# Two decays of a scan moved between two norms on ScalarE, and the experts' first layer issued one sample ahead on TensorE

## The chip, the cores and the metric

The kernel runs on one core of a Trainium2 chip. The metric is the device time of one execution in microseconds (us). The engines run side by side, each through its own list of instructions in order, and meet only at semaphores: TensorE (PE in the rows, PEld its weight loads), VectorE (DVE), ScalarE (ACT), GpSimd (POOL) and SyncE (SP), whose queue issues nearly all of the DMAs.

## The reference, cut to what matters

Eight samples of 800 tokens (T=32 by J=25) and 128 channels go through three parts:

```python
x = x + mamba(group_norm(x))          # 256 inner channels, 16 states, a scan over T
t = t + attention(layer_norm(t))      # 8 heads, 800 x 800 scores for each sample
t = t + experts(layer_norm(t))        # 2 of 8 experts for a sample
# inside mamba, for every inner channel d and state s:
dA  = exp(dt[t, d] * A[d, s])
h_t = dA_t * h_(t-1) + dt * xc * B    # y_t = sum over s of h_t * C
# inside experts, for the sample's two experts e, weighted:
y = gelu(f @ W1[e] + b1[e]) @ W2[e] + b2[e]
out = layer_norm(sum_e w_e * y_e + f) * gamma + beta, added to t
```

Which two experts a sample takes follows from the mean over its tokens and from the routing of all eight samples together. So no expert can start before the last sample is through attention.

## The kernel before, in words

**The turns.** `turns` writes nine turns out in full. In a turn `steps(n, m, f)` does the attention of sample n, the scan of sample m and the group norm of sample f, with n = m - 1 and f = m + 1; then `front(n, m, f)` ends attention of n (output projection, second layer norm), ends the scan part of m (output projection, first layer norm) and begins f (input projections, convolution, dt). The next turn's steps then scan f.

**The scan.** There are 32 steps for a sample. Step i takes ScalarE's `dA = exp(dt_rep * a)` (L851), VectorE's product `dbu` in PSUM (L1138) and VectorE's scan into `hst` (L1145), and then GpSimd's product with C (L733). `dA` and `hst` have two buffers each. `dt_rep[gi]` holds dt of 32 channels, each on four partitions; it comes from DRAM (L540), as four transfers that SP issues in `front`, each followed by one of `u_rep` (L546). `dt_in[gi]` counts their landings. A step with i of 2 or more waits for the scan two steps before it.

**The end of front on ScalarE.** `exp_and_ln(1)` (L795, L797) for sample f, then the second norm of n, `norm_apply(norm2, ...)` (eight activations of 100x128, L777), then the first norm of m, `norm_apply(norm1, ...)` (eight more, L777) once GpSimd has given its factors (`ln1_std`, L691), then the copy `fT` (L837). The steps of the next turn begin with dA of step 0 (L851), the copy `lnT` (L859), dA of step 1, and the copies of q and k (L862, L865).

**Who waits for them.** TensorE transposes the normed tokens in `hst` (L1277, `ln1T_up`). ScalarE copies the result to `lnT`, TensorE multiplies it to q and k (L1283 through `over_spans`), and VectorE splits them into bf16 parts (`low_parts`, L1122 to L1124). VectorE's first two scans write into `hst`, so they wait for `ln1T_up` too.

**The experts' stage.** It is a loop of four iterations with two samples each (z = 0, 1), each engine with its own. SP loads a sample's `fT_e`, two `w1_e` and two `b1_e` (semaphore `e_w1_in[z]`), then w2, b2 and f. TensorE does layer one in four products of 128x800 (L1535, in the rows L1283, banks 0 to 3 in turn), ScalarE takes gelu of each (L906, `h_ready`) and scales w2 (L910), TensorE does layer two (64 matmuls, L1542, banks 4 and 5 or 6 and 7). VectorE adds it to f (L1257), takes the statistics (L934 to L944), GpSimd the power -0.5 (L681), VectorE applies the norm (L948) and gamma (L1263), and prepares b2 and f of the next sample (L1252, L1253, L1255). GpSimd adds beta and the residual and sends the result out (L749, L753, L755). At the end of an iteration GpSimd waits for both samples' output to have landed (L757).

Of the kernel before, what the change touches and what calls it, by code (L numbers as in the profile page):

```python
# [32 lines left out]
def mamba_attention_moe(nc, x, w_in_t, conv_w, conv_b, w_xp_t, w_dt_t, b_dt, a_log, d_skip, w_out_t,  # L33
# [4 lines left out]
    ACT = mybir.ActivationFunctionType  # L38
# [3 lines left out]
    B, T, J, C = x.shape  # L42
    TOK = T * J
    P = 128
# [9 lines left out]
    FC = F // P  # L54
    TOPK = 2
    TT = 100
    NT = TOK // TT
# [3 lines left out]
    BANK = 512  # L61
# [11 lines left out]
    NG = P // DG  # L73
# [6 lines left out]
    with ctx:  # L80
# [23 lines left out]
        a_sb = sb("a_sb", [P, NC_ * NG, NSG])  # L104
# [35 lines left out]
        dt_rep = sb("dt_rep", [P, NG, TOK])  # L140
        u_rep = sb("u_rep", [P, NG, TOK])
        dA = sb("dA", [P, 2, TOK])
# [58 lines left out]
        w1_e = pair(conv_acc, TOPK * F, k=TOPK, f=F)  # L201
        w2_e = pair(dt_sb, TOPK * F, k=TOPK, a=FC, c=C)
        w2_s = pair(xc, TOPK * F, k=TOPK, a=FC, c=C)
        lnf_tok = over(dt_rep, NT * C, rows=TT, k=NT, c=C)
        fT_e = [u_rep[:, z, :] for z in range(2)]
        hidden = [[t[:, i, :] for t in tiles for i in range(2)] for tiles in ((dA, hst), (z_act, sp_e))]
# [14 lines left out]
        PS = ctx.enter_context(nc.psum_tensor("PS", [P, 8 * BANK], f32))  # L221
# [41 lines left out]
        a_ready = sem("a_ready")  # L263
# [35 lines left out]
        def step(i):  # L299

            rnd, gi = divmod(i, NG)
            ck, sg = divmod(rnd, NSG)
            return ck, sg, gi, rnd
# [4 lines left out]
        dt_in = [sig(f"dt_in{k}", 16 * NC_) for k in range(NG)]  # L308
# [3 lines left out]
        dA_ready = sig("dA_ready", NSTEP)  # L312
        scan_done = sig("scan_done", NSTEP)
# [75 lines left out]
        e_w1_in = sigs("e_w1_in", 16 * (2 * TOPK + 1))  # L389
# [3 lines left out]
        e_w2_scaled = freeings("e_w2_scaled")  # L393
# [367 lines left out]
        def _(act):  # L761
# [13 lines left out]
            def norm_apply(tiles, src, dst):  # L775
                for k in range(NT):
                    last = nc.scalar.activation(dst[:, k, :], src[:, k, :], ACT.Identity, scale=tiles["r"][:, 1, k:k + 1],  # L777
                                                bias=tiles["r"][:, 0, k:k + 1])
                return last

            def front(n, m, f):
                def silu_x(ck):

                    if m is not None:
                        act.wait_ge(y_ready[ck].sem, y_ready[ck].at(m, 1))
                    act.wait_ge(conv_done.sem, conv_done.at(f, ck + 1))
                    nc.scalar.activation(in_jt(xc[:, ck, :]), by_tj(sp_e[:, ck, :]), ACT.Silu).then_inc(silu_done.sem, 1)

                def silu_z(ck):
                    act.wait_ge(xz_up.sem, xz_up.at(f, (2, NC_ + 2)[ck]))  # L790
                    nc.scalar.activation(in_jt(z_act[:, ck, :]), by_tj(wide(2 * (1 - ck))), ACT.Silu).then_inc(silu_done.sem, 1)

                def exp_and_ln(ck):
                    act.wait_ge(dt_abs.sem, dt_abs.at(f, ck + 1))
                    nc.scalar.activation(sp_e[:, ck, :], sp_e[:, ck, :], ACT.Exp, scale=-1.0).then_inc(sp_exp.sem, 1)  # L795
                    act.wait_ge(sp_exp.sem, sp_exp.at(f, ck + 1))
                    nc.scalar.activation(sp_l[:, ck, :], sp_e[:, ck, :], ACT.Ln, bias=1.0).then_inc(sp_ln.sem, 1)  # L797

                def absolute(ck):
                    act.wait_ge(dt_up.sem, dt_up.at(f, ck + 1))  # L800
                    nc.scalar.activation(sp_e[:, ck, :], wide(2 * (1 - ck)), ACT.Abs, bias=b_dt_sb[:, ck:ck + 1]).then_inc(dt_abs.sem, 1)

                if n is not None:
                    act.wait_ge(oT_up.sem, oT_up.at(n, 1))
                    nc.scalar.copy(oT[:, :].rearrange("p (a t) -> p a t", a=2), halves(4)).then_inc(oT_ready.sem, 1)
                if f is not None:
                    silu_x(0)
                    silu_z(0)
                if n is not None:
                    act.wait_ge(proj_up.sem, proj_up.at(n, 1))  # L810
                    nc.scalar.activation(oT[:, :], wide(6), ACT.Relu, bias=proj_b_sb[:, 0:1]).then_inc(att_ready.sem, 1)
                if f is not None:
                    silu_x(1)
                    silu_z(1)
                    act.wait_ge(xd_up.sem, xd_up.at(f, 1))
                    nc.scalar.copy(xd[:, :], wide(2)).then_inc(xd_ready.sem, 1)
                    absolute(0)
                    exp_and_ln(0)
                if m is not None:
                    act.wait_ge(out_up.sem, out_up.at(m, 1))  # L820
                    for k in range(NT):
                        last = nc.scalar.activation(sq[:, k, :], tokens(4)[:, k, :], ACT.Square, accum_out=rms_v[:, 0, k:k + 1])
                    last.then_inc(rms_sq.sem, 1)
                if f is not None:
                    absolute(1)
                    act.wait_ge(dt_abs.sem, dt_abs.at(f, 2))
                    nc.scalar.activation(dt_sb[:, 1, :], wide(0), ACT.Relu, bias=b_dt_sb[:, 1:2]).then_inc(dt_relu1.sem, 1)
                    exp_and_ln(1)
                if n is not None:
                    act.wait_ge(ln2_std.sem, ln2_std.at(n, 1))  # L830
                    norm_apply(norm2, t2, f_tok).then_inc(ln2_ready.sem, 1)
                if m is not None:
                    act.wait_ge(ln1_std.sem, ln1_std.at(m, 1))
                    norm_apply(norm1, t1, ln1_tok).then_inc(ln1_ready.sem, 1)
                if n is not None:
                    act.wait_ge(fT_up.sem, fT_up.at(n, 1))
                    nc.scalar.activation(fT.rearrange("p (a t) -> p a t", a=2), halves(4), ACT.Copy,  # L837
                                         accum_out=x_mean[:, n:n + 1]).then_inc(fT_ready.sem, 1)
                if m is None and f is not None:
                    act.wait_ge(a_ready, 1)  # L840

            def steps(n, m, f):
                for i in range(NSTEP):
                    if m is not None:

                        ck, sg, gi, rnd = step(i)
                        if sg == 0:
                            act.wait_ge(dt_in[gi].sem, dt_in[gi].at(m, 16 * (ck + 1)))
                        if i >= 2:
                            act.wait_ge(scan_done.sem, scan_done.at(m, i - 1))  # L850
                        nc.scalar.activation(dA[:, i % 2, :].rearrange("p (j t) -> p j t", t=T)[:, :, 1:T],  # L851
                                             dt_rep[:, gi, :].rearrange("p (j t) -> p j t", t=T)[:, :, 1:T],
                                             ACT.Exp, scale=a_sb[:, ck * NG + gi, sg:sg + 1]).then_inc(dA_ready.sem, 1)
                    if n is not None:
                        if i == 0:
                            act.wait_ge(ln1T_up.sem, ln1T_up.at(n, 1))
# [413 lines left out]
        def _(pe):  # L1270
# [9 lines left out]
            def over_spans(b, lhsT, rhs, start=True, stop=True):  # L1280

                for at, width in SPANS:
                    last = nc.tensor.matmul(PS[:, b * BANK + at:b * BANK + at + width], lhsT, rhs[:, at:at + width],  # L1283
                                            start=start, stop=stop)
                return last
# [239 lines left out]
            pe.wait_ge(w_all_ready, 1)  # L1525


            with nc.tensor.Fori(0, B // 2) as n:
                for z in range(2):
                    pe.wait_ge(e_w1_in[z].sem, e_w1_in[z].at(n, e_w1_in[z].per_turn))  # L1530
                    for i in range(TOPK * FC):
                        k, fc = divmod(i, FC)
                        if i >= 2:
                            pe.wait_ge(h_ready[z].sem, h_ready[z].at(n, i - 1))
                        over_spans(2 * (i % 2), w1_e[z][:, k, fc * P:(fc + 1) * P], fT_e[z]).then_inc(h_up[z].sem, 1)  # L1535
                    pe.wait_ge(h_ready[z].sem, h_ready[z].at(n, TOPK * FC))
                    pe.wait_ge(e_w2_scaled[z].sem, e_w2_scaled[z].at(n, 1))
                    pe.wait_ge(res_read[z].sem, res_read[z].at(n, 0))
                    for kt in range(NT):
                        o = (4 + 2 * z) * BANK + kt * C  # L1540
                        for i in range(TOPK * FC):
                            last = nc.tensor.matmul(PS[0:TT, o:o + C], hidden[z][i][:, kt * TT:(kt + 1) * TT], w2_s[z][:, i // FC, i % FC, :],  # L1542
                                                    start=(i == 0), stop=(i == TOPK * FC - 1))
                    last.then_inc(y_e_up[z].sem, 1)


# [32 lines left out]
```

## Time and profile before

| what | value |
|---|---|
| median of three executions | 1883.69 us (1883.29 to 1889.07) |
| the profiled execution, its own time | 1883.54 us |
| its span, first to last instruction | 1881.9 us |
| mean granted TensorE clock | 0.82 of full speed |
| one turn, first norm to first norm | 196.4 to 198.0 us |
| experts' stage, first layer one to the end | 1730.4 to 1881.9 us |

The span is 1.6 us shorter than the execution's own time. In a row of a timeline the first number is the start in us from the start of the span, the second is the duration of the group, `x8` says how many instructions are merged, and the brackets tell how long the engine sat idle before it and what ended that. A row of DMA issues ends with KB for each and the time in us from the start of the issue to the landing.

### The profile page before, as it was taken

Reading aid. Unit: us, or ns where it says so; the run is one execution under the profiler, and the core shown is the slowest. Engines: PE = TensorE matmul, PEld = TensorE weight load, DVE = VectorE, ACT = ScalarE, POOL = GpSimd, SP = SyncE. Lnnn points to the kernel's source line nnn. Section 1 sums busy time; section 2 is a strip of 40 time slices with the busy share of each in tenths; the row PEclk is TensorE's granted clock in tenths of the full one; section 3 lists DMA queues with packets and bytes.
Section 4 is the critical chain, followed back from the end, with each engine's and each line's share of the span. In section 5 each row is a group of like instructions: output and inputs, shape, how many; then the busy total and the mean of one; then the engine's idle time right before and its main releaser. Section 6 shows DMA issues by size and latency. Waiting matters only on the chain. (4 is left out here: it accounts for less than half of the span.)

```text
span 1881.9 us, 21900 instructions
## 1 busy us (share of the span) xinstructions
PE 1193.2 (63%) x7072; PEld 518.3 (28%) x7072; DVE 1426.9 (76%) x2371; ACT 1085.5 (58%) x1985; POOL 629.3 (33%) x364
## 2 busy tenths in 40 slices
PE   4115377855785478638873788377846773883883
PEld 2002132232223222313232323232222222322773
DVE  4796888878887887889878888888878873602685
ACT  3333557674777378636864676657675762672330
POOL 2363325423351335231533153325422441000344
PEclk9556688977897789868995889679977896897997
DMA  2430633055304631271217140733054303102551
GB/s 58 153 135 11 196 66 123 19 192 99 115 27 156 135 106 36 102 188 44 98 38 219 35 131 13 222 66 124 18 194 88 123 20 85 22 1 81 151 135 47
DMA packets 88344, 182.13 MB, mean 97 GB/s; under 512 B 15442, under 2 KB 42894, under 8 KB 88238
## 3 DMA queue, kind: packets, MB, share of 16 engines
q1 hardware_dynamic: 85950, 174.27, 32.4%
q0 software_dynamic: 1408, 3.29, 0.7%
q10 hardware_dynamic: 880, 3.28, 0.6%
q8 instruction: 52, 0.85, 0.2%
q14 instruction: 54, 0.44, 0.1%
HBM read 143.61 MB, written 36.86 MB: 96 GB/s over the span
## 5 line engine op out<-in xcount | busy, mean ns | idle before, releaser
L1145 DVE TENSOR_TENSOR_SCAN hst<-dA,PS 128x800 f32<-128x800 f32 x256 | 466.1, 1821 | 115.1 <-ACT dA L851 95.1
L887 ACT ACTIVATE probs<-PS 128x400 f32<-128x400 f32 x800 | 341.8, 524 | 101.5 <-PE PS L1448 100.5
L851 ACT ACTIVATE dA<-dt_rep,a_sb 128x775 f32<-128x775 f32 x256 | 242.7, 951 | 172.4 <-DVE hst L1145 168.0
L1448 PE MATMUL PS<-q_stack,k_stack 99*128 99x400 bf16 (+1 forms) x896 | 234.4, 355 | 89.4 <-ACT probs L887 47.3
L877 ACT ACTIVATE probs<-PS 128x400 f32<-128x400 f32 x400 | 201.7, 504 | 137.2 <-PE PS L1415 115.3
L1138 DVE TENSOR_TENSOR PS<-u_rep,b_rep 128x800 f32<-128x800 f32 x256 | 267.7, 1046 | 16.4 <-DMA u_rep<-u_dram 5.7
L733 POOL TENSOR_TENSOR dt_sb<-hst,c_rep 128x800 f32<-128x800 f32 x88 | 165.5, 1881 | 340.4 <-DVE PS L1138 340.4
L1172 DVE CUSTOM_DVE_ANT_0 probs<-PS,probs 128x400 f32<-128x400 f32 x400 | 219.2, 573 | 45.7 <-issue 18.7
L733 POOL TENSOR_TENSOR sp_l<-hst,c_rep 128x800 f32<-128x800 f32 x88 | 165.6, 1881 | 153.9 <-DVE PS L1138 134.2
L1433 PE MATMUL PS<-probs,v_ext 128*32 128x400 f32 (+1 forms) x1792 | 200.6, 525 | 14.5 <-DVE o_raw L1193 8.9
L1414 PE MATMUL PS<-k_stack,q_stack 96*128 96x400 bf16 (+1 forms) x448 | 143.9, 357 | 97.1 <-DVE k_neg L1167 97.1
L681 POOL TENSOR_TENSOR norm_r<-norm_r,neg_half 100x8 f32<-100x8 f32 x24 | 49.3, 2053 | 360.0 <-DVE norm_r L944 345.0
L1448 PEld LDWEIGHTS PS<-q_stack,k_stack 99*128 99x128 bf16 (+1 forms) x896 | 66.5, 97 | 338.6 <-ACT probs L887 243.1
L1295 PE MATMUL PS<-dt_sb,fold 128*32 128x512 f32 (+1 forms) x352 | 124.0, 595 | 50.3 <-POOL lnT L733 28.0
L1420 PE MATMUL PS<-k_stack,q_stack 96*128 96x400 bf16 (+1 forms) x448 | 143.2, 356 | 9.5 <-DVE q_max L1172 8.9
L1415 PE MATMUL PS<-k_neg,q_stack 96*128 96x400 bf16 (+1 forms) x448 | 143.4, 355 | 0.0
L733 POOL TENSOR_TENSOR lnT<-hst,c_rep 128x800 f32<-128x800 f32 x40 | 75.8, 1896 | 197.1 <-DVE PS L1138 197.1
L1295 PE MATMUL PS<-sp_l,fold 128*32 128x512 f32 (+1 forms) x352 | 124.0, 595 | 0.0
L733 POOL TENSOR_TENSOR xd<-hst,c_rep 128x800 f32<-128x800 f32 x40 | 75.1, 1876 | 71.5 <-DVE PS L1138 71.5
L1295 PE MATMUL PS<-xd,fold 128*32 128x512 f32 (+1 forms) x160 | 84.0, 661 | 19.7 <-POOL sp_l L733 19.7
L1295 PE MATMUL PS<-lnT,fold 128*32 128x512 f32 (+1 forms) x160 | 84.0, 661 | 0.0
L1283 PE MATMUL PS<-xnT,w_in_sb 128*128 128x288 f32 (+1 forms) x128 | 55.8, 574 | 41.1 <-DVE sp_e L1018 24.6
(214 smaller groups left out, 1894.8 us busy)
## 6 DMA issues: line engine op xcount, KB each, us to landing
b_rep<-b_dram SPq DMA_DIRECT2D x64, 400.0 KB, 3.8
c_rep<-c_dram SPq DMA_DIRECT2D x64, 400.0 KB, 4.0
dt_rep<-dt_dram SPq DMA_DIRECT2D x64, 400.0 KB, 6.1
u_rep<-u_dram SPq DMA_DIRECT2D x64, 400.0 KB, 6.4
q_stack<-parts_dram SPq DMA_DIRECT2D x96, 100.0 KB, 5.4
k_stack<-parts_dram SPq DMA_DIRECT2D x96, 100.0 KB, 6.8
dt_dram<-dt_sb SPq DMA_DIRECT2D x16, 400.0 KB, 3.6
u_dram<-sp_l SPq DMA_DIRECT2D x16, 400.0 KB, 3.5
```

Source lines behind the costliest of these rows:

```text
L733: nc.gpsimd.tensor_tensor(g[i % NGB], hst[:, i % 2, :], c_rep[:, rnd % NBB, :], ALU.mult).then_inc(g_ready.sem, 1)
L851: nc.scalar.activation(dA[:, i % 2, :].rearrange("p (j t) -> p j t", t=T)[:, :, 1:T], dt_rep[:, gi, :].rearrange("p (j t) -> p j t", t=T)[ ...
L877: nc.scalar.activation(probs[:, k % NPROB, :], bank(5 + 2 * (k % 2), HALF), ACT.Relu).then_inc(relu_ready.sem, 1)
L887: nc.scalar.activation(probs[:, j % NPROB, :], bank(4 + j % 3, HALF), ACT.Exp, scale=ATT_SCALE).then_inc(probs_ready.sem, 1)
L1138: nc.vector.tensor_tensor(dbu, u_rep[:, gi, :], b_rep[:, k, :], ALU.mult).then_inc(dbu_ready.sem, 1)
L1145: nc.vector.tensor_tensor_scan(hst[:, i % 2, :], dA[:, i % 2, :], dbu, 0.0, ALU.mult, ALU.add).then_inc(scan_done.sem, 1)
L1172: nc.vector.tensor_tensor_reduce(probs[:, j % NPROB, :], bank(4 + 2 * (j % 2), HALF), probs[:, j % NPROB, :], 1.0, LOWEST, ALU.add, ALU.ma ...
L1295: last = nc.tensor.matmul(PS[gi * DG:(gi + 1) * DG, at:at + width], fold[:, :], g[(rnd * NG + gi) % NGB][:, at:at + width], start=(sg == 0 ...
L1414: nc.tensor.matmul(bank(5 + 2 * (k % 2), HALF)[strip], q, k_stack[0:KST, h, HALF:TOK], start=True, stop=False)
L1415: last = nc.tensor.matmul(bank(5 + 2 * (k % 2), HALF)[strip], q, k_neg[:, h, :], start=False, stop=True)
L1433: last = nc.tensor.matmul(PS[32 * q:32 * (q + 1), 7 * BANK:7 * BANK + HALF], v_ext[keys, kt, h, :], probs[keys, j % NPROB, :], start=(kt = ...
L1448: last = nc.tensor.matmul(bank(4 + j % 3, HALF)[strip], k_stack[:, h, kt * P:kt * P + strip.stop - strip.start], q_stack[:, h, q0:q0 + HAL ...
```

## The change

On ScalarE the decay of a step becomes a function `decay(m, i)`. `front` calls it for sample f and steps 0 and 1 between the second norm of n and the first norm of m; `steps` calls it from step 2 on. The wait for the constants (`a_ready`) moves ahead with it. On TensorE the loop of the experts' stage is written out for eight samples. Layer one of sample bt+1 now stands ahead of layer two of sample bt. As layer one reuses banks 0 to 3, its first two products wait for the third and the fourth gelu of the sample before. The other engines' lists stay as they are. Lines that the cut leaves out of the old loop over i are the same wait and activation, and out of `second_layer` the matmuls of layer two.

```diff
                 if n is not None:
                     act.wait_ge(ln2_std.sem, ln2_std.at(n, 1))
                     norm_apply(norm2, t2, f_tok).then_inc(ln2_ready.sem, 1)
+                if m is None and f is not None:
+                    act.wait_ge(a_ready, 1)
+                if f is not None:
+                    for i in range(2):
+                        decay(f, i)
                 if m is not None:
                     act.wait_ge(ln1_std.sem, ln1_std.at(m, 1))
                     norm_apply(norm1, t1, ln1_tok).then_inc(ln1_ready.sem, 1)
...
+            def decay(m, i):
+
+                ck, sg, gi, rnd = step(i)
+                if sg == 0:
+                    act.wait_ge(dt_in[gi].sem, dt_in[gi].at(m, 16 * (ck + 1)))
+                if i >= 2:
+                    act.wait_ge(scan_done.sem, scan_done.at(m, i - 1))
+                nc.scalar.activation(dA[:, i % 2, :].rearrange("p (j t) -> p j t", t=T)[:, :, 1:T],
+                                     dt_rep[:, gi, :].rearrange("p (j t) -> p j t", t=T)[:, :, 1:T],
+                                     ACT.Exp, scale=a_sb[:, ck * NG + gi, sg:sg + 1]).then_inc(dA_ready.sem, 1)
+
             def steps(n, m, f):
                 for i in range(NSTEP):
-                    if m is not None:
...
+                    if m is not None and i >= 2:
+                        decay(m, i)
...
+            def first_layer(bt):
+
+                n, z = divmod(bt, 2)
+                pe.wait_ge(e_w1_in[z].sem, e_w1_in[z].at(n, e_w1_in[z].per_turn))
+                for i in range(TOPK * FC):
+                    k, fc = divmod(i, FC)
+                    if i >= 2:
+                        pe.wait_ge(h_ready[z].sem, h_ready[z].at(n, i - 1))
+                    elif bt > 0:
+                        nb, zb = divmod(bt - 1, 2)
+                        pe.wait_ge(h_ready[zb].sem, h_ready[zb].at(nb, TOPK * FC - 1 + i))
+                    over_spans(2 * (i % 2), w1_e[z][:, k, fc * P:(fc + 1) * P], fT_e[z]).then_inc(h_up[z].sem, 1)
+            def second_layer(bt):
+
+                n, z = divmod(bt, 2)
+                pe.wait_ge(h_ready[z].sem, h_ready[z].at(n, TOPK * FC))
+                pe.wait_ge(e_w2_scaled[z].sem, e_w2_scaled[z].at(n, 1))
+                pe.wait_ge(res_read[z].sem, res_read[z].at(n, 0))
...
+            first_layer(0)
+            for bt in range(B):
+                if bt + 1 < B:
+                    first_layer(bt + 1)
+                second_layer(bt)
```

## Rows read from the trace of the kernel before

**Rows 1.** The page, busy time, share of the span and instructions of each engine.
```profile
PE 1193.2 (63%) x7072; PEld 518.3 (28%) x7072; DVE 1426.9 (76%) x2371; ACT 1085.5 (58%) x1985; POOL 629.3 (33%) x364
```

**Rows 2.** Timeline of ScalarE at the end of turn 1's front.
```profile
403.16 3.19 ACT L777 ACTIVATE hst<-t,norm_r 100x128 f32<-100x128 f32 x8 [2.86 <-POOL norm_r L691]
...
407.18 1.28 ACT L851 ACT_TABLE_LOAD   x1
408.47 0.94 ACT L851 ACTIVATE dA<-dt_rep,a_sb 128x775 f32<-128x775 f32 x1
409.32 0.81 ACT L859 COPY lnT<-PS 128x800 f32<-128x800 f32 x1
...
413.25 0.83 ACT L862 CAST q_part<-PS 128x800 bf16<-128x800 f32 x1 [2.29 <-PE PS L1283]
```

**Rows 3.** Timeline of TensorE there, the transposes of the normed tokens.
```profile
406.49 1.57 PE L1277 MATMUL PS<-ident,hst 100*128 100x100 f32 x8 [4.55 <-ACT hst L777]
```

**Rows 4.** Timeline of VectorE in the first steps of turn 2.
```profile
409.44 1.82 DVE L1145 TENSOR_TENSOR_SCAN hst<-dA,PS 128x800 f32<-128x800 f32 x1 [3.42 <-ACT dA L851]
...
414.24 0.96 DVE L1122 TENSOR_TENSOR part_rest<-PS,q_part 128x800 f32<-128x800 f32 x1
...
439.69 1.11 DVE L982 TENSOR_SCALAR xnT<-PS,grp 128x800 f32<-128x800 f32 x1 [0.64 <-POOL grp L681]
```

**Rows 5.** Timeline of SP, the issue of the second dt_rep for turn 2.
```profile
395.25 0.60 SPq L540 DMA_DIRECT2D dt_rep<-dt_dram  x1
```

**Rows 6.** DMA issues of the stretch 395.2 to 395.5, with the time to landing.
```profile
dt_rep<-dt_dram SPq DMA_DIRECT2D x1, 400.0 KB, 6.2
```

**Rows 7.** Timeline of the turn before it, TensorE's transposes and VectorE's first scan.
```profile
209.56 1.57 PE L1277 MATMUL PS<-ident,hst 100*128 100x100 f32 x8 [17.49 <-ACT hst L777]
211.70 1.82 DVE L1145 TENSOR_TENSOR_SCAN hst<-dA,PS 128x800 f32<-128x800 f32 x1 [2.61 <-ACT dA L851]
```

**Rows 8.** Timeline of ScalarE at the last scan, the last decays and the next norm.
```profile
1539.31 1.77 ACT L851 ACTIVATE dA<-dt_rep,a_sb 128x775 f32<-128x775 f32 x2
...
1560.41 3.18 ACT L777 ACTIVATE o_tok<-t,norm_r 100x128 f32<-100x128 f32 x8 [0.19 <-POOL norm_r L691]
```

**Rows 9.** Timeline of TensorE in the experts' stage, layer one and two in turn.
```profile
1730.42 7.34 PE L1283 MATMUL PS<-u_rep,conv_acc 128*128 128x512 f32 x16 [6.50 <-DMA b_e<-in_L_ffn_b]
1739.64 0.68 PE L1542 MATMUL PS<-xc,dA 128*100 128x128 f32 x4 [1.89 <-ACT xc L910]
...
1748.37 5.57 PE L1283 MATMUL PS<-u_rep,conv_acc 128*128 128x512 f32 x16
1755.80 0.65 PE L1542 MATMUL PS<-xc,z_act 128*100 128x128 f32 x4 [1.86 <-ACT sp_e L906]
...
1762.84 5.54 PE L1283 MATMUL PS<-u_rep,conv_acc 128*128 128x512 f32 x16
...
1793.61 5.54 PE L1283 MATMUL PS<-u_rep,conv_acc 128*128 128x512 f32 x16
```

**Rows 10.** Timeline of VectorE there, the sums with layer two.
```profile
1748.58 1.22 DVE L1257 TENSOR_TENSOR t<-probs,PS 100x1024 f32<-100x1024 f32 x1 [8.11 <-PE PS L1542]
...
1763.97 1.22 DVE L1257 TENSOR_TENSOR t<-probs,PS 100x1024 f32<-100x1024 f32 x1
...
1796.25 1.22 DVE L1257 TENSOR_TENSOR t<-probs,PS 100x1024 f32<-100x1024 f32 x1
```

**Rows 11.** Timeline of SP, the last issue for layer one of the second sample.
```profile
1735.36 0.33 SPq L642 DMA_DIRECT2D b_e<-in_L_ffn_b  x1
```

**Rows 12.** DMA issues of the stretch 1735.3 to 1735.4, with the time to landing.
```profile
b_e<-in_L_ffn_b SPq DMA_DIRECT2D x1, 1.0 KB, 4.7
```

**Rows 13.** Windows; after the busy times the granted clock, DMA share and GB/s.
```profile
1742.00:1744.00 2.00, 2.00 (x11) 2.00 (x11) 0.00 (x0) 0.00 (x0) 0.00 (x0) 0.50 1.02 278
```

**Rows 14.** Timeline of GpSimd, an iteration's last output sum and the next one's first power.
```profile
1775.51 2.35 POOL L753 TENSOR_TENSOR x_sum<-x_sum,c_rep 100x1024 f32<-100x1024 f32 x1
...
1784.74 1.67 POOL L681 TENSOR_TENSOR norm_r<-norm_r,neg_half 100x8 f32<-100x8 f32 x1 [5.06 <-DMA out<-x_sum]
```

More of the change, by code:

```diff
@@ L838, in front @@
                                          accum_out=x_mean[:, n:n + 1]).then_inc(fT_ready.sem, 1)
-                if m is None and f is not None:
-                    act.wait_ge(a_ready, 1)
+            def decay(m, i):
[7 more added lines that the diff above has]
+                                     ACT.Exp, scale=a_sb[:, ck * NG + gi, sg:sg + 1]).then_inc(dA_ready.sem, 1)
             def steps(n, m, f):
                 for i in range(NSTEP):
-                    if m is not None:
[L846 to L853, printed above, removed]
+                    if m is not None and i >= 2:
+                        decay(m, i)
                     if n is not None:
@@ L1525, in _ @@
             pe.wait_ge(w_all_ready, 1)
-            with nc.tensor.Fori(0, B // 2) as n:
-                for z in range(2):
-                    pe.wait_ge(e_w1_in[z].sem, e_w1_in[z].at(n, e_w1_in[z].per_turn))
-                    for i in range(TOPK * FC):
[L1532 to L1544, printed above, removed]
@@ new lines, in second_layer @@
+            def second_layer(bt):
[3 more added lines that the diff above has]
+                pe.wait_ge(res_read[z].sem, res_read[z].at(n, 0))
+                for kt in range(NT):
+                    o = (4 + 2 * z) * BANK + kt * C
+                    for i in range(TOPK * FC):
+                        last = nc.tensor.matmul(PS[0:TT, o:o + C], hidden[z][i][:, kt * TT:(kt + 1) * TT], w2_s[z][:, i // FC, i % FC, :],
+                                                start=(i == 0), stop=(i == TOPK * FC - 1))
+                last.then_inc(y_e_up[z].sem, 1)
```

## The prediction

> **What bounds the kernel now.** I read the page's busy times first. VectorE is busy for 76% of the span and no engine is full [rows 1], so each end of this change has to be read in its own stretch. For the norms I then read the timelines of ScalarE, TensorE and VectorE around one boundary of turns, the one at 400 to 415. ScalarE sits idle for 2.86 behind the second norm until GpSimd's factors let it start the first norm at 403.16, so the second ended at 400.30 [rows 2]. Behind that norm everything is in a row: TensorE's transposes end at 406.49 + 1.57 = 408.06 [rows 3], but ScalarE is then in the copy `fT`, a table load (407.18) and the decay of step 0 (408.47), so `lnT` is copied only at 409.32 [rows 2] and VectorE's first scan waits 3.42 and starts at 409.44, when that decay ends [rows 4]. From there VectorE's rows follow each other; up to the start of the maxima the one idle time is the 0.64 at 439.69, a wait on GpSimd that VectorE's own result starts [rows 4]. So what the first scan gains is passed on.
>
> In the experts' stage I read TensorE and VectorE side by side. TensorE waits 1.86 to 1.89 for the last gelu or the scaled w2 before each layer two [rows 9], which looks like the thing to fill. But only the first sum with layer two waits for TensorE (8.11, start 1748.58). The second starts at 1763.97, with no idle time ahead of it [rows 10], 1.1 after TensorE had turned to the next sample at 1762.84 [rows 9]. The fourth starts at 1796.25 [rows 10], and TensorE had been done at 1793.61 [rows 9], so TensorE's lead grows. Two samples take 1796.25 - 1763.97 = 32.3 on VectorE and 1793.61 - 1762.84 = 30.8 on TensorE. The stage is bound by the chain of VectorE and GpSimd with, once an iteration, GpSimd's wait for the output to land (5.06 [rows 14]). What TensorE can still move is the start of that chain.
>
> **Part one, the decays.** Two activations and one table load for exp move; nothing is added. In the gap after 400.30 come the load, 1.29 from start to start (408.47 - 407.18), and two decays. Two in a row take 1.77 [rows 8], and 0.85 is the step from one to its follower (409.32 - 408.47 [rows 2]). That would put the norm at 400.31 + 1.29 + 2 x 0.85 = 403.30 instead of 403.16, so 0.14 later. The decays also need `dt_rep`. The second one's transfer is issued at 395.25 [rows 5] and lands 6.2 later [rows 6], at 401.45. The first was issued and landed before it. The second decay wants it at 400.31 + 1.29 + 0.85 = 402.45, so there is 1.0 of slack. A norm needs no table of its own: at 1560.41 it runs after decays with no load between [rows 8], so there is no second load. SP's and GpSimd's queues issue what they did, in the same order, and nobody is passed but the norm itself.
>
> Then the transposes end at 408.06 + 0.14 = 408.20. ScalarE has only `fT` to do by then, and copies `lnT` at 408.22 instead of 409.32: 1.10 earlier. The first scan starts at 408.23 instead of 409.44: 1.21 earlier. The split of q needs both: its copy ends at 413.25 + 0.83 [rows 2] = 414.08, now 412.98, and VectorE came to it at 414.24 [rows 4], now 413.03. So the turn gains 1.1 to 1.2. I take 1.15. Six boundaries are alike (turns 1 to 6; the last turn has no f). In turn 0 there is no second norm, and ScalarE is idle for longer. There the transposes end at 211.13 and the scan starts at 211.70 [rows 7], so it gains 0.5 at most; 0.4 taken. Sum: 6 x 1.15 + 0.4 = **-7.3**. Bounds: nothing gained (0), and all of the 1.21 and 0.57 (-7.8).
>
> **Part two, the order on TensorE.** Layer two of the first sample now stands behind layer one of the second. That one needs its weights. The last of the transfers, b1 of the second expert, is issued at 1735.36 [rows 11] and lands 4.7 later [rows 12], at 1740.1. Layer one of the first sample ends at 1737.76 and its layer two started at 1739.64 [rows 9]; now TensorE idles until 1740.1. A layer one then takes 5.57 [rows 9]. Its gelus keep pace, as they do in those 5.57. Layer two took 1748.37 - 1739.64 = 8.73 the first time and 1762.84 - 1755.80 = 7.04 the second [rows 9]; in the first the granted clock stood at half for some 3 us, 1.2 of 2.4 GHz [rows 13], behind a stretch with the wait ahead of it. I keep one such stretch, since the wait ahead of 1740.1 is longer than before. The first sum then starts at 1740.1 + 5.57 + 8.73 + 0.2 (1748.58 - 1748.37) = 1754.6 instead of 1748.58: **+6.0**. Bounds: without the slow stretch +4.3, with two of them +7.7.
>
> After that everything on VectorE and GpSimd is the same chain, 6 later. Does TensorE keep ahead? The second sum wants layer two at 1763.97 + 6.0 = 1770.0. TensorE ends the first layer two at 1754.4, layer one of the third sample at 1760.0 and layer two of the second at 1767.0 (1768.7 with a slow stretch), so it is 1.3 to 3 ahead. Later ScalarE holds it: gelu of sample bt+1 stands behind ScalarE's wait for the output sum of sample bt-2 (`fin_ready`), which ends at 1775.51 + 2.35 = 1777.86 [rows 14] for the sample whose sum with layer two began at 1763.97 [rows 10], 14 behind it. Then gelu, the last two products of layer one and a layer two follow, 1 + 3 + 7 to 9, in all 25 to 27 behind it, while the sum of bt is due two samples, 32.3, behind it. So 5 are left. The eight waits of 1.9 that the order fills give nothing, because the sums did not wait for them. They were the cover; if VectorE's chain were 2 shorter a sample, they would count. The list written out costs nothing: TensorE's lists of the turns are written out as well. The residual's transfer now starts close to the output's and may hold it a little; the output's wait is 5.06 once an iteration [rows 14]. A few tenths for each of three iterations stay within the bounds.
>
> **Sum.** 1883.54 - 7.3 + 6.0 = 1882.2 for the profiled execution. The median stands 0.15 above it, so 1882.4. The change is two effects that nearly cancel.
>
> **The rivals.**
>
> *The norm comes later than the decays come earlier.* The point is 1.2: if the first norm starts that much later, the scan starts when it did. A late landing of `dt_rep` by more than its slack of 1.0 does it, or a dearer table load. Against it: six landings that lie alike, and the 1.29 at 407.18. Then part one gives nothing and the time is 1883.7 + 6.0 = 1889.7, slower. Chance 0.15. The Trainium skill has a rule here that speaks against the change: "ScalarE: Activation LUTs", What ACT_TABLE_LOAD costs, counts the load at 1283 ns and a drain of 1380 ns behind it, 2.66 us in all for each change of set. By this page the norm would start 1.5 later than before and the first scan about 0.2 later, and the whole would come to an estimated 1890 or 1891. This case's trace shows the 1283 ns, but the next activation starts 1.29 after the load, so I go by the row.
>
> *TensorE is the bound of the experts' stage after all.* Then eight waits of 1.9 go, 15 us, and with part one the time is 1883.7 - 7.3 - 15 = 1861. For it speaks only that TensorE is the busiest engine there; against it the sums that start later than TensorE is done [rows 9, 10]. Chance 0.07.
>
> *The first sum is late by less.* The stretch at half clock doesn't come, or the turns give all of their 7.8: 1883.7 - 7.8 + 4.3 = 1880.2, and some less if later turns gain in passing. Chance 0.13.
>
> *The gain of the turns is half swallowed,* because a stage later in the turn takes its time from a clock stretch or a transfer that doesn't move: 1883.7 - 3.7 + 6.0 = 1886.0. Against it: in VectorE's rows no such wait shows. Chance 0.13.
>
> **The numbers.** My forecast, 1882.4, has 0.52; its own range is 1881 to 1884.5. 0.3% is 5.7 us, about what a measurement of this kernel can tell from no change, so faster begins below 1878.0 and slower above 1889.4. Faster: the second rival and the lower end of the third and of the forecast, 0.19. Slower: most of the first rival and some of a longer output wait, 0.17. The same: 0.64. The range takes in the fourth rival and the bound of the third and reaches to the first: 1876 to 1890.
>
> **What would show it.** In the profile after: ScalarE's norm at a boundary starts 0.1 to 0.2 after GpSimd's factors with two decays ahead of it, no idle time of 2.86; the first scan waits for the transposes and not for dA; a turn takes 1.1 less. In the experts' stage the first L1542 starts near 1745.7 less the shift of 7, the first sum waits some 14 instead of 8, and from the first sum to the end the time is as before. I am wrong if a second table load shows, if the norm waits for `dt_rep`, or if later sums wait for TensorE.

## The result and the profile after

The changed kernel takes 1883.55 us in the median of 20 executions (1880.13 to 1889.75), the kernel before takes 1888.36 us on the same occasion (20 executions, 1883.15 to 1895.78). The ratio is 0.9972, 95% interval 0.9962 to 0.9983: 5.3 us faster (3.2 to 7.2), and so just inside the 0.3% that I called no change. The forecast was 1882.4 us and "the same", the time is 1.2 above it. But the forecast difference, -1.3, is too small by 4 and lies outside the measured interval. That the time was hit all the same is luck: the forecast was built on three executions, whose median of 1883.69 stands at the low end of what the kernel before does, and the two errors nearly cancel.

In microseconds a ratio below stands for itself times 1888, and intervals are 95%.

The timelines of ScalarE, VectorE and GpSimd of the changed kernel at the end of turn 1's front, where [rows 2] and [rows 4] show the kernel before:

```profile
397.63 1.28 ACT L852 ACT_TABLE_LOAD   x1
398.92 1.77 ACT L852 ACTIVATE dA<-dt_rep,a_sb 128x775 f32<-128x775 f32 x2
400.60 3.18 ACT L777 ACTIVATE hst<-t,norm_r 100x128 f32<-100x128 f32 x8
...
405.53 0.82 ACT L865 COPY lnT<-PS 128x800 f32<-128x800 f32 x1 [0.94 <-PE PS L1283]
...
405.58 1.82 DVE L1151 TENSOR_TENSOR_SCAN hst<-dA,PS 128x800 f32<-128x800 f32 x1 [2.23 <-PE PS L1283]
...
410.38 0.97 DVE L1128 TENSOR_TENSOR part_rest<-PS,q_part 128x800 f32<-128x800 f32 x1
...
399.91 0.54 POOL L691 TENSOR_TENSOR norm_r<-norm_r,norm_mv 100x8 f32<-100x8 f32 x1
```

The 2.86 of idle time ahead of the first norm are gone; a load and two decays fill them, and the norm follows with none left. It starts 0.15 behind the end of GpSimd's factors (400.60 and 399.91 + 0.54), where the forecast said 0.14. There is one table load, as before, and the first decay starts 1.29 after it. From the norm to the scan it is now 4.98 instead of 6.28, and the scan waits for the transposes and no longer for `dA`. The split of q stands 4.80 behind the scan, as before. Turn 0 goes otherwise than I wrote. There the second decay waits 2.30 for its transfer, and the norm runs behind it:

```profile
203.23 0.94 ACT L852 ACTIVATE dA<-dt_rep,a_sb 128x775 f32<-128x775 f32 x1 [2.30 <-DMA dt_rep<-dt_dram]
204.65 2.81 ACT L777 ACTIVATE hst<-t,norm_r 100x128 f32<-100x128 f32 x7 [0.48 <-POOL norm_r L691]
```

The norm still waits 0.48 for its factors, so the late transfer costs nothing there.

The timelines of TensorE, VectorE and GpSimd of the changed kernel in the experts' stage, to be read against [rows 9], [rows 10] and [rows 14] (the second layer one's wait ends with the landing of b1 of the second sample):

```profile
1723.80 7.58 PE L1289 MATMUL PS<-u_rep,conv_acc 128*128 128x512 f32 x16 [6.58 <-DMA b_e<-in_L_ffn_b]
1733.23 7.33 PE L1289 MATMUL PS<-u_rep,conv_acc 128*128 128x512 f32 x16 [1.86 <-DMA b_e<-in_L_ffn_b]
1740.41 0.60 PE L1556 MATMUL PS<-xc,dA 128*100 128x128 f32 x4
...
1747.39 5.54 PE L1289 MATMUL PS<-u_rep,conv_acc 128*128 128x512 f32 x16
...
1747.59 1.22 DVE L1263 TENSOR_TENSOR t<-probs,PS 100x1024 f32<-100x1024 f32 x1 [13.95 <-PE PS L1556]
...
1762.97 1.22 DVE L1263 TENSOR_TENSOR t<-probs,PS 100x1024 f32<-100x1024 f32 x1
...
1795.29 1.22 DVE L1263 TENSOR_TENSOR t<-probs,PS 100x1024 f32<-100x1024 f32 x1
...
1783.79 1.67 POOL L681 TENSOR_TENSOR norm_r<-norm_r,neg_half 100x8 f32<-100x8 f32 x1 [5.12 <-DMA out<-x_sum]
```

Layer two follows layer one with no wait, as the order means it to. But the first sum now stands 23.79 behind the start of the first layer one and not 18.16: 5.6 later. It waits 13.95 where it waited 8.11. The second sum comes 15.4 behind the first, as before, with no idle time ahead of it, and the fourth 32.3 behind the second, as before. So none of the waits that TensorE lost was worth anything here. Layer two took 6.98, where it had taken 8.73 [rows 9]; the stretch at half clock had come before it, in the second layer one. The windows of that execution show it (the clock is the third number from the right):

```profile
1735.00:1737.00 2.00, 2.00 (x4) 0.82 (x4) 0.00 (x0) 0.93 (x1) 0.00 (x0) 0.50 0.95 260
1737.00:1740.40 3.40, 3.40 (x10) 1.94 (x9) 0.00 (x0) 1.85 (x2) 0.00 (x0) 0.85 0.90 223
1740.40:1747.40 7.00, 7.00 (x66) 6.99 (x65) 0.00 (x0) 1.72 (x3) 0.00 (x0) 1.00 0.27 81
```

In these two profiled executions the first layer one starts 6.6 earlier (1723.80 against 1730.42) and the stage behind it is 5.9 longer. Together that is the 0.7 by which the spans differ, 1881.2 and 1881.9.

### The profile page after: what moved, and what is told of

Its sections match the earlier page's. It is cut to its first block and busy times, and to the rows that moved or that the text cites. A ratio compares the mean times of both kernels' runs of the same rounds, so it can differ in the third digit from the quotient of the medians.

```text
span 1881.2 us, 21878 instructions
## 1 busy us (share of the span) xinstructions
PE 1195.4 (64%) x7072; PEld 515.8 (27%) x7072; DVE 1427.3 (76%) x2371; ACT 1084.7 (58%) x1985; POOL 629.1 (33%) x364
## 5 line engine op out<-in xcount | busy, mean ns | idle before, releaser
L733 POOL TENSOR_TENSOR lnT<-hst,c_rep 128x800 f32<-128x800 f32 x40 | 76.1, 1903 | 196.4 <-DVE PS L1144 196.4
```

The source lines that it names most:

```text
L733: nc.gpsimd.tensor_tensor(g[i % NGB], hst[:, i % 2, :], c_rep[:, rnd % NBB, :], ALU.mult).then_inc(g_ready.sem, 1)
```

## The experiments

**The kernel before against itself** gives what can be told apart, and a second profile.

> The kernel before against itself, for its spread and a second profile of it. Every theory: no difference, ratio 1.000 within 0.2%. If executions spread by several us, as 1883 to 1896 did, its profile shows which stage differs from the first one: the turns (196.4 to 198.0 us each there), or the experts' stage (151.5 us there).

The ratio is 0.9998 (0.9981 to 1.0016), median 1887.8. Its profiled execution took 1887.73, and from turn 2 on its turns, from first scan to first scan, are all 198.0 long. In the first profiled execution turns 1 to 6 take 196.4 to 198.0, 197.4 in the mean. But the turns don't make the difference between the two: the last scan starts at 1543.61 in the first and at 1543.47 in the second. The 4.2 by which the spans differ (1881.9 and 1886.1) arise right behind it. VectorE's sum with the output projection and a window there, first of the first profile, then of the second:

```profile
1554.55 1.22 DVE L1069 TENSOR_TENSOR t<-t,PS 100x1024 f32<-100x1024 f32 x1 [2.65 <-PE PS L1361]
...
1551.00:1554.00 3.00, 1.98 (x9) 1.05 (x9) 0.90 (x1) 0.93 (x1) 0.00 (x0) 1.00 0.00 0
```

```profile
1558.73 1.22 DVE L1069 TENSOR_TENSOR t<-t,PS 100x1024 f32<-100x1024 f32 x1 [5.66 <-PE PS L1361]
...
1551.00:1554.00 3.00, 2.08 (x7) 1.26 (x6) 2.04 (x2) 0.82 (x1) 0.00 (x0) 0.50 0.00 0
```

TensorE's granted clock (third from the right) is 1.00 in the one and 0.50 in the other, that is 2.4 and 1.2 GHz, and the sum comes 10.9 and 15.3 behind the last scan.

**The decays alone.** In `front`, ahead of the first norm, and nothing in the experts' stage:

```diff
+                if f is not None:
+                    for i in range(2):
+                        decay(f, i)
                 if m is not None:
                     act.wait_ge(ln1_std.sem, ln1_std.at(m, 1))
```

> Only the two decays between the norms; TensorE's order in the experts' stage as before. Theory A (the prediction): -7.3 us against before, from 1.1 to 1.2 a turn. Theory B (the turns give more than the first scan shows, as the measured -5.3 us of the whole change would want with a late start of 6): -11 us. Theory C (the turns are right and the experts' stage costs less in the median than in its one profile): -7.3 us here and +2 us in the run with the order alone.

The ratio is 0.9951 (0.9935 to 0.9967), 9.3 faster; median 1878.22. All turns but the first take 196.1 to 196.3: against the profile above the gain of a turn is 1.7, not 1.15. Against the first profile of before it is 1.2, and between the order alone and the whole change, below, 1.5. The last scan starts 9.9 earlier than above (1533.55 against 1543.47), and the first layer one 11.6 earlier (1723.24 against 1734.80), with the clock behind the last scan in it; 1.1 are given back behind that.

To see where a turn's 1.7 come from I cut it at VectorE's `o_rec`, where front begins. The timeline of VectorE, first the kernel before, then the decays alone:

```profile
756.71 0.56 DVE L1046 RECIPROCAL o_rec<-PS 100x16 f32<-100x16 f32 x4
...
801.76 1.82 DVE L1145 TENSOR_TENSOR_SCAN hst<-dA,PS 128x800 f32<-128x800 f32 x1 [3.42 <-ACT dA L851]
...
954.68 0.57 DVE L1046 RECIPROCAL o_rec<-PS 100x16 f32<-100x16 f32 x4
```

```profile
753.62 0.57 DVE L1052 RECIPROCAL o_rec<-PS 100x16 f32<-100x16 f32 x4
...
797.50 1.82 DVE L1151 TENSOR_TENSOR_SCAN hst<-dA,PS 128x800 f32<-128x800 f32 x1 [2.24 <-PE PS L1283]
...
949.97 0.57 DVE L1052 RECIPROCAL o_rec<-PS 100x16 f32<-100x16 f32 x4
```

The front to the first scan takes 45.05 and then 43.88: 1.17, the step that I forecast at 1.1 to 1.2, and it is 1.17 to 1.20 in every turn. The rest of the turn takes 152.92 and then 152.47, another 0.45 in a part that the change doesn't touch. The windows show one thing that differs there, TensorE's granted clock (behind the busy times of the five engines come clock, DMA share and GB/s). Below them stands VectorE's scan that follows. First the kernel before, from 120.2 behind its first scan, then the decays alone, from 121.2 behind theirs, then the order alone (the run below), which has the decays where they were:

```profile
922.00:925.40 3.40, 3.33 (x13) 0.70 (x13) 2.43 (x2) 2.86 (x8) 1.12 (x1) 0.50 0.38 120
...
925.40:929.00 3.60, 3.60 (x17) 0.78 (x20) 2.65 (x3) 3.06 (x8) 1.88 (x1) 0.54 0.01 2
...
931.21 1.82 DVE L1145 TENSOR_TENSOR_SCAN hst<-dA,PS 128x800 f32<-128x800 f32 x1 [1.64 <-ACT dA L851]
```

```profile
918.70:922.00 3.30, 3.30 (x17) 0.69 (x20) 2.82 (x2) 2.78 (x8) 0.59 (x1) 0.55 0.38 115
922.00:925.40 3.40, 3.11 (x23) 0.68 (x15) 2.52 (x2) 3.06 (x7) 1.89 (x1) 1.00 0.09 8
...
926.49 1.82 DVE L1151 TENSOR_TENSOR_SCAN hst<-dA,PS 128x800 f32<-128x800 f32 x1 [0.79 <-ACT dA L852]
```

```profile
923.00:926.40 3.40, 3.40 (x17) 0.70 (x14) 1.15 (x1) 2.51 (x5) 1.88 (x1) 0.54 0.50 125
...
932.45 1.82 DVE L1145 TENSOR_TENSOR_SCAN hst<-dA,PS 128x800 f32<-128x800 f32 x1 [0.79 <-ACT dA L851]
...
843.99 0.57 DVE L1172 CUSTOM_DVE_ANT_0 probs<-PS,probs 128x400 f32<-128x400 f32 x1 [0.42 <-issue]
```

In this part of the turn the kernel before has some 7 us at 1.2 of 2.4 GHz, with the decays some 3.3, and the scan waits 0.85 less. But the length of this stretch does not make the length of the turn. The order alone has the short stretch and the short wait too, and its turn, from 803.10 to 1001.00, is still 197.9 long; so are turns of the first profile of before. There VectorE idles some 0.4 before each of five of its maxima (the last row is one of them), where the second profile has this twice. Over the whole turn the half clock adds up to 67 or 68 us in the second profile of before and to 62 to 70 with the decays. So where the 0.45 come from stays open: small waits move from one place of the turn to another, and I have no run that moves the clock alone.

**The order alone.** The change's `first_layer` and `second_layer`, and ScalarE's list as before.

```diff
+            first_layer(0)
+            for bt in range(B):
+                if bt + 1 < B:
+                    first_layer(bt + 1)
+                second_layer(bt)
```

> Only TensorE's list of the experts' stage in the new order; decays as before. Theory A: +6.0 us (first sum with layer two 23.7 instead of 18.2 us behind the start of the first layer one, as the profile of the change has it: +5.6). Theory B: +6 us. Theory C: +2 us. The rival that TensorE bounds the stage: faster by 15 us.

The ratio is 1.0053 (1.0033 to 1.0072), 10 slower (6 to 14); median 1896.78. In the trace the first sum starts 23.77 behind the first layer one (1758.48 and 1734.71), 5.9 more than the 17.87 of the kernel before in its own run, and the stage takes 158.6 against 151.3. So the trace says 5.9 at the first sum and 7.3 over the stage, and the ratio's interval takes both in. The whole change stands at -5.3 and the decays at -9.3, 4 apart.

**The whole change again**, on the same chip as the three above.

> The changed kernel once more beside the two halves on the same chip. Theory A: the sum of the halves, -7.3 + 6.0 = -1.3 us, in the interval of -5.3 only if before's executions were slow ones. Theory B: -11 + 6 = -5 us. Theory C: -7.3 + 2 = -5 us. If the halves don't add, the shift of one moves the other's clock stretches.

The ratio is 0.998 (0.9965 to 0.9995), 3.8 faster; median 1885.36. The turns take 195.9 to 196.3, as with the decays alone, and the stage 158.7, as with the order alone. In the traces the two parts add. In the times they agree with that only within their intervals: -9.3 and +10 would give +0.7, and -3.8 was measured.

**One decay instead of two** tells whether it is the decays that pay, or the norm that no longer stands between the two.

```diff
-                    for i in range(2):
+                    for i in range(1):
                         decay(f, i)
...
-                    if m is not None and i >= 2:
+                    if m is not None and i >= 1:
```

> Only the decay of step 0 stands between the norms; the decay of step 1 stays in the steps; TensorE's order as before. Theory A (the gain is what the first scan no longer waits for, less the delay of the norm): the norm starts exactly with GpSimd's factors, first scan 1.35 earlier than before instead of 1.21, a turn of 196.2 us or less, the whole as the two decays alone (-9.3 us) or up to 1 us better. Rival (the second decay's early place carries part of the gain of 1.7 us a turn): a turn of 196.8 us or more and the whole 3 us worse than the two decays alone.

The ratio is 0.9941 (0.992 to 0.9961), 11.1 faster, median 1876.54, turns 195.9 to 196.3. The timeline of ScalarE and VectorE at a boundary:

```profile
594.11 1.28 ACT L852 ACT_TABLE_LOAD   x1
595.41 0.94 ACT L852 ACTIVATE dA<-dt_rep,a_sb 128x775 f32<-128x775 f32 x1
596.97 3.19 ACT L777 ACTIVATE hst<-t,norm_r 100x128 f32<-100x128 f32 x8 [0.62 <-POOL norm_r L691]
...
601.96 1.82 DVE L1151 TENSOR_TENSOR_SCAN hst<-dA,PS 128x800 f32<-128x800 f32 x1 [2.12 <-PE PS L1283]
```

As far as the times can tell, the first decay and its table load are the whole of part one. The scan waits for the transposes as it does with two, and the norm has 0.62 to spare, so nothing is pushed late.

**The norm held later.** With both decays moved, a spare activation of 100x512 stands ahead of each first norm. It takes 0.61, half of the 1.2 that my first rival needed.

```diff
+                    act_order.after(act, 0, nc.scalar.activation(spare[:, :], t1[:, 0:4, :].rearrange("p k c -> p (k c)"), ACT.Identity))
                     norm_apply(norm1, t1, ln1_tok).then_inc(ln1_ready.sem, 1)
```

> The two decays moved, and one spare activation (100x512, about 0.6 to 0.7 us with the wait for its end) ahead of each first norm, so that everything behind it comes that much later. Its result is used nowhere. Theory L (a turn is the sum of its parts): each turn 196.3 + 0.65 = 197.0 us, the whole 5 us worse than the decays alone. Theory K (a turn falls between rhythms by where its half-clock stretches fall: 196.3 with 3.4 us of them in the scores' stage and 198.0 with 6.8 us): a turn jumps to 197.5 or 198.0 us, the whole 8 to 10 us worse than the decays alone, as slow as before though the first scan starts 0.6 us earlier behind the factors.

The ratio is 0.9973 (0.9962 to 0.9985), 5.1 faster instead of 9.3; median 1880.98. The norm of turn 1 starts 2.33 behind the first decay instead of 1.68. Six times 0.65 are 3.9, against 4.2 measured (0.4 to 8 with both intervals, from two chips, each against before on its own): the times fit a norm whose lateness is paid in full, and can't rule out half or double. In turn 1 the scan starts 4.99 behind the norm, as in the changed kernel. So the step that the rival named exists, and the change doesn't reach it. The profiled execution is the slowest of the seven, and its turns scatter (196.1 to 199.9) and fit neither of the two theories; the size rests on the times.

**TensorE's list written out, in the old order.**

```diff
-            first_layer(0)
             for bt in range(B):
-                if bt + 1 < B:
-                    first_layer(bt + 1)
+                first_layer(bt)
                 second_layer(bt)
```

> Decays as before; TensorE's loop of the experts' stage written out for eight samples in the old order. Theory A: no difference (ratio 1.000), first sum with layer two 18 us behind the start of the first layer one. Rival (writing out costs, for instance instructions fetched late): +1 to +4 us, which would explain why the order alone measured +10 instead of +6.

The ratio is 1.0003 (0.9983 to 1.0023). Writing the list out costs nothing that can be told within 4 us, and in its trace the stage takes 151.0, against 151.3 in the kernel before. So part two is the order.

**The order from the second sample on**, so that the first sum isn't held.

```diff
             first_layer(0)
-            for bt in range(B):
+            second_layer(0)
+            first_layer(1)
+            for bt in range(1, B):
```

> The changed kernel, but TensorE does layer two of the first sample before layer one of the second; from the second sample on the new order. Theory A (the order costs its late start alone, and the new order later gives nothing): first sum 18 us behind the start of the first layer one, and the whole as the decays alone, -9.3 us, at most 1 us worse for the output's wait. Rival (the new order also slows the sums that follow, by the traffic or ScalarE's queue): -6 us or worse. Rival (the order helps once its start is free): -12 us or better.

The ratio is 0.9964 (0.9947 to 0.998), 6.8 faster, where I had expected all of the decays' 9.3 or at most 1 less. The timeline of VectorE shows why:

```profile
1733.59 1.22 DVE L1263 TENSOR_TENSOR t<-probs,PS 100x1024 f32<-100x1024 f32 x1 [6.31 <-PE PS L1556]
...
1753.06 1.22 DVE L1263 TENSOR_TENSOR t<-probs,PS 100x1024 f32<-100x1024 f32 x1 [4.11 <-PE PS L1556]
```

The first sum is early (16.2 behind the first layer one), but the second stands 19.5 behind it instead of 15.4. Its layer two now stands behind layer one of the third sample. At this point TensorE has no lead yet, and whatever is put ahead is paid. That is 4.1 late; as this first sum stands 2.2 earlier than with the decays alone (16.2 and not 18.4), the stage is 2.4 longer.

**The bound of the stage.** The wait that stands in the chain of VectorE and GpSimd is that for the output at the end of an iteration. With the decays moved, I put it ahead of the instruction that writes the buffer again:

```diff
-            with nc.gpsimd.Fori(0, B // 2) as n:
+            for n in range(B // 2):
...
+                    if n > 0:
+                        pool.wait_ge(out_stored[z].sem, out_stored[z].at(n, 0))
...
-                for z in range(2):
-                    pool.wait_ge(out_stored[z].sem, out_stored[z].at(n, 16))
+            for z in range(2):
+                pool.wait_ge(out_stored[z].sem, out_stored[z].at(B // 2, 0))
```

> The decays alone, and GpSimd waits for a sample's output to have landed only before it writes that buffer again, instead of at the end of each iteration; its loop is written out for that. Theory A: VectorE's chain no longer waits 3.2 instead of 1.8 us once an iteration, so 3 x 1.5 = 4.5 us less than the decays alone: -13.8 us, if TensorE's old order (15.3 to 15.4 us a sample) doesn't bind first; it is then within 0.1 us of being the bound. Rival (the output's wait is covered): as the decays alone, -9.3 us.

The ratio is 0.9924 (0.9898 to 0.9951), 14.3 faster, median 1872.88. The timeline of GpSimd, and VectorE's third sum:

```profile
1776.04 1.67 POOL L681 TENSOR_TENSOR norm_r<-norm_r,neg_half 100x8 f32<-100x8 f32 x1 [4.22 <-DVE norm_r L952]
...
1772.12 1.22 DVE L1265 TENSOR_TENSOR t<-probs,PS 100x1024 f32<-100x1024 f32 x1 [0.27 <-PE PS L1550]
```

GpSimd waits for VectorE and no longer for its transfer. The stage takes 147.0 instead of 152.4. GpSimd's loop is written out with it, and no run has that alone. The third sum waits 0.27 for TensorE: the two are now level, and this is the point from which the order could begin to count.

**Where TensorE bounds.** To get well beyond this point, two kernels leave out the bias `b2`, so their output lacks it: VectorE is three instructions shorter for a sample. One has the decays and the old order, the other the whole change.

```diff
-                    ethen(nc.vector.tensor_scalar(b2_s[z][:, :], b2_e[z][:, 0, :], w_all[0:TT, weight[0]], None, ALU.mult))
-                    ethen(nc.vector.scalar_tensor_tensor(b2_s[z][:, :], b2_e[z][:, 1, :], w_all[0:TT, weight[1]], b2_s[z][:, :],
-                                                         ALU.mult, ALU.add))
-                    ethen(nc.vector.tensor_tensor(f_e[z], f_e[z], b2_s[z][:, :].unsqueeze(1).to_broadcast([TT, NT, C]), ALU.add))
```

> The decays alone, old order on TensorE; VectorE leaves out the experts' bias b2 (three instructions a sample, some 6.1 us), so that its chain is about 9.3 us a sample and TensorE's old order of 15.3 us a sample bounds the stage. The output lacks b2. Theory A: a sample each 15.3 us, the stage about 4.5 us shorter than with the decays alone (the output's wait goes too), -14 us against before.

> The whole change, and VectorE leaves out b2 as in the run beside it. Theory A: now the new order pays, a sample each 13 us or less instead of 15.3 us, seven times 2.3 = 16 us less its late start of 6: 8 to 10 us better than the run beside it, -22 to -24 us against before. Rival (the order gives nothing even where TensorE bounds, because ScalarE's wait for an output sum or SP's loads hold it): 6 us worse than the run beside it.

Old order: 0.9922 (0.9908 to 0.9935), median 1872.11. New order: 0.9942 (0.9929 to 0.9956), median 1874.55. I had expected the new order to win here by 8 to 10; its ratio is 3.8 us the worse, the median 2.4, with intervals that just overlap. It wins nothing. VectorE's chain of waits in the old order (us in total, times, longest):

```profile
DVE t L1259 <- PE PS L1544: 59.3, 8, 24.8
```

Every sum waits for TensorE there, so the waits between its layers are now in the way. The new order takes them out, and it still takes 101.9 from the first sum to the last, against 103.1. The first sum stands 22.2 behind the first layer one and not 18.4, and the end comes 2.5 later behind the last sum, since that one finds GpSimd still at work on the sample before. Of the seven sums behind the first, five still wait for TensorE. Between the first sum and the last the wait has moved to another place. The timelines of GpSimd, ScalarE and TensorE with the new order:

```profile
1769.37 1.07 POOL L755 DMA_DIRECT2D out<-x_sum  x1 [0.75 <-POOL x_sum L753]
1780.04 1.67 POOL L681 TENSOR_TENSOR norm_r<-norm_r,neg_half 100x8 f32<-100x8 f32 x1 [9.60 <-DMA out<-x_sum]
...
1787.76 2.34 POOL L753 TENSOR_TENSOR x_tok<-x_tok,b_rep 100x1024 f32<-100x1024 f32 x1 [0.18 <-POOL x_tok L749]
...
1790.73 1.75 ACT L912 ACTIVATE z_act<-PS,b_e 128x800 f32<-128x800 f32 x2 [14.09 <-POOL x_tok L753]
...
1791.71 4.34 PE L1285 MATMUL PS<-u_rep,conv_acc 128*128 128x512 f32 x8 [7.15 <-ACT z_act L912]
```

Read upwards: TensorE waits 7.15 for a gelu, the gelu waits 14.09 because ScalarE's list holds it behind the output sum of two samples back, that sum is late because GpSimd waited 9.60 for the first output to land. The DMA issues of that stretch say why, first with the new order, then with the old one (KB, us to landing):

```profile
out<-x_sum POOLq DMA_DIRECT2D x1, 400.0 KB, 10.2
```

```profile
out<-x_sum POOLq DMA_DIRECT2D x1, 400.0 KB, 5.6
```

In the new order TensorE frees its operands earlier, SP issues the next sample's `fT_e` at 1770.58, 1.2 behind the output, and the weights follow: from 1770 to 1780 the queues moved 219 GB/s. The old order's output is issued at 1772.68 and the next `fT_e` only at 1780.60; in the 5.6 that it took to land the queues moved 88 GB/s. The 9.60 stand in the first iteration alone. In the two later ones GpSimd waits 5.9 and 5.8, and the chain above is read for one place only.

**The best of both.** One decay moved, the old order, and GpSimd's wait late.

> The best pieces: one decay between the norms, TensorE's order as before, and GpSimd's wait for the landed output only before it writes that buffer again. Theory A: -11 - 5 = -16 us against before (ratio 0.9915).

The ratio is 0.9928 (0.9915 to 0.9942), 13.6 faster, median 1873.08. It is as fast as the version with two decays and beats both kernels, the changed one by some 8.

## Why the prediction was right and where it was off

*The decays.* The mechanism was right at each point: the gap of 2.86 takes the load and both decays, the norm has its factors by then, there is no second load, and the scan waits for the transposes. By the step from front to scan it gains 1.17 where I took 1.15. The term was mis-sized all the same. "Six boundaries ... 1.15" counted nothing beyond the boundary. The times give 9.3 (6.2 to 12.3), not 7.3, and the last scan starts 9.4 earlier in the first pair of profiles (1534.18 against 1543.61) and 9.9 in the second. The 0.4 for turn 0 can't be checked: that turn takes 152.6 and 148.4 in the two profiles of before, 150.1 and 148.6 in the two of the change. At the first layer one the first pair reads only 6.6, since behind the last scan the kernel before had the fast clock in that execution.

*The order.* "+6.0" was right in the trace: 5.6 and 5.9 at the first sum, 5.9 to 7.3 over the stage. By steps: the wait for b1 of the second sample ended 9.43 behind the first layer one, where I had 9.7; layer one took 7.18 to layer two's start, not 5.57, and layer two 6.98, not 8.73. The last two errors cancel, 1.6 against 1.75, so that the sum is this close owes something to luck. The half clock came one step earlier than I put it, and once, as I put it. The later sums were not touched.

*The waits of 1.9.* They were cover, as forecast. But my sentence that they would count if VectorE's chain were 2 shorter a sample is refuted in part: without `b2`, 6.2 shorter a sample (1762.97 - 1756.73 in the rows of the last section), the sums do wait for TensorE, and the order still gains only 1.2 from first sum to last. I had counted ScalarE's wait for the output sum as having 5 to spare. A shorter chain and a slower landing use that up. A kernel with this order and the late wait for the output, which would tell how much of it the landing alone takes, wasn't run.

*The rivals.* The late norm is a mechanism that exists, by the times (4.2 for six times 0.65), and the change doesn't set it off. The second, that TensorE bounds the stage, is refuted by the order alone, slower by 10. "Late by less" named the right direction for the first part, for another reason. Half of the turns' gain swallowed: the contrary happened.

*The page's figure.* In the timeline above, the first decay starts 1.29 after the load starts, and the norm 1.68 after that. "ScalarE: Activation LUTs", What ACT_TABLE_LOAD costs, in the Trainium skill, counts a drain of 1380 ns behind the load. No row here has it on the path, and the whole did not come to 1890.

*The base.* The sum was made against 1883.54 and moved to a median of three. The kernel before stands at 1888.36 over 20 executions, so a sum near the right one on the wrong base hid an error of 4 in the difference. What stays open is what decides, from one execution to the next, which clock the stretch behind the last scan gets, and how the small waits of a turn are placed.

## What to carry to other kernels

Work that stands between a result and its consumer on an in-order engine can fill a wait ahead of it: look for the idle time before the producer and check that each moved instruction's own input has landed by then. An engine's waits are worth filling only if its consumer waits for it there, and before it has a lead, whatever is put ahead of its first result is paid in full. Take a forecast's base from many executions: two profiles of the same kernel differ here by 4.2, as much as the forecast's error, and all of it stands in one place. And where a gain is seen beside a change of the clock, look for a run with the same clock and without the gain before you put the one down to the other.

## What the runs showed of the hardware

VectorE's first scaling of b2 is a 100x128 operation. The timeline of VectorE and GpSimd of the changed kernel, first with GpSimd idle, then beside its addition of beta:

```profile
1731.57 0.28 DVE L1258 TENSOR_SCALAR b_s<-b_e,w_all 100x128 f32<-100x128 f32 x1 [14.14 <-DMA probs<-f_dram]
...
1756.73 2.36 DVE L1258 TENSOR_SCALAR b_s<-b_e,w_all 100x128 f32<-100x128 f32 x1 [0.15 <-DVE dt_rep L1269]
1759.25 2.43 DVE L1259 SCALAR_TENSOR_TENSOR b_s<-b_e,w_all,b_s 100x128 f32<-100x128 f32 x1 [0.16 <-DVE b_s L1258]
...
1756.66 2.35 POOL L749 TENSOR_TENSOR x_tok<-dt_rep,beta_sb 100x1024 f32<-100x1024 f32 x1 [3.52 <-DVE dt_rep L1269]
1759.18 2.35 POOL L753 TENSOR_TENSOR x_tok<-x_tok,b_rep 100x1024 f32<-100x1024 f32 x1 [0.18 <-POOL x_tok L749]
```

The same operation takes 0.28 by itself and 2.36 when it starts just behind one of GpSimd's, and it ends when that one ends. The second does the same: 2.43, and 0.35 at 1732.03 with GpSimd idle. So 3.5 to 4.2 of VectorE's 15.4 for a sample are an estimate of what these two lose beside GpSimd; no run moves GpSimd's additions away. And the same kernel, with the same instructions, starts the first layer one at 1730.42 in one execution and at 1734.80 in another, by the granted clock of 1.00 or 0.50 in the stretch behind the last scan.
